# A graph layer and a picked FFN on one core: ScalarE copies the out-weights of each table chunk to a plane of their own before TensorE reads them

### What does this kernel compute?

```python
feat_in = h @ W_in + b_in            # h: 6250 nodes x 256, float32
feat_out = h @ W_out + b_out
a_in = jax.ops.segment_sum(feat_in[src] * iw[:, None], dst, num_segments=N)    # 200000 edges, dst sorted
a_out = jax.ops.segment_sum(feat_out[dst] * ow[:, None], src, num_segments=N)
...
```

### What does the change do?

- ScalarE copies the ow words of a chunk from `t_buf` to a contiguous plane `t_ow` (`take_ow`, 128 partitions x 1024 words for a full chunk), and the out-sum matmuls read `t_ow`. There is one plane, so a copy waits until the out-sums of the chunk before are done.
- A table buffer is free for the next load once the copy, TensorE's turns and VectorE's turns of its chunk are done; the out-sums no longer hold it.
- TensorE turns the slot of chunk k+1 between the out-sums and the in-sums of chunk k (`turn_last`), in the last chunk of a group behind the in-sums.
- The next clearing of the ring is issued by ScalarE behind its last copy of the group, and no longer behind the copy of the in-sums.
- Space: `rel_hotT` now shares the buffer of `rel_hot`, so VectorE's two makings of the hot rows wait for other events; `ones` is made a second time for the part behind (hunks left out); the row of zeros that all clears read has 256 words and no longer 392, so a clear is cut into pieces of 1024 bytes and no longer 1568.

```diff
--- before.py
+++ after.py
@@ -101,7 +101,6 @@
 
         fixed = Cut(work, WORK)
         ident = fixed.take(P)
-        ones = fixed.take(P)
         col_b = fixed.take(P // 2).bitcast(bf16)
         number = fixed.take(WC)
         rel = fixed.take(SLOTS)
@@ -110,7 +109,7 @@
         needg_i = fixed.take(NG).bitcast(i32)
         flags = fixed.take(8)
         disorder = flags[:, 5:6].bitcast(i32)
-        ZW = 392
+        ZW = 256
         zero = fixed.take(ZW)
         assert 2 * NPAD % ZW == 0
         zero_b = zero.bitcast(bf16)
...
@@ -214,12 +214,14 @@
 
         dense = Cut(work, WORK, WORDS_FIXED)
         t_buf = [dense.take(SG * CB * P * 2).rearrange("p (i n s) -> p i n s", i=SG, s=2) for _ in range(TBUF)]
+        t_ow = dense.take(SG * CB * P).rearrange("p (i n) -> p i n", i=SG)
         t_iw = [dense.take(CB * SG * P).rearrange("p (b i r) -> p b i r", b=CB, i=SG) for _ in range(2)]
         Q = 32
         stage = dense.take(SG * D).rearrange("p (i d) -> p i d", i=SG)
         fo_t = stage
         rel_hot = dense.take(SG * P).rearrange("p (i n) -> p i n", i=SG)
-        rel_hotT = dense.take(SG * P)
+
+        rel_hotT = rel_hot.rearrange("p i n -> p (i n)")
         f_rows = dense.take(SG * D).rearrange("p (i d) -> p i d", i=SG)
 
 
...
@@ -363,6 +366,7 @@
         rows_landed = sem("rows_landed")
         tt_ready = sem("tt_ready")
         tr_done = sem("tr_done")
+        ow_ready = sem("ow_ready")
         last_ready = sem("last_ready")
         aout_done = sem("aout_done")
         aout_added = sem("aout_added")
@@ -495,7 +499,8 @@
                 for ch in range(CHUNKS):
                     k, n = j * CHUNKS + ch, blocks_in[ch] * P
                     if k >= TBUF:
-                        sp.wait_ge(aout_done, k - TBUF + 1)
+                        sp.wait_ge(ow_ready, k - TBUF + 1)
+                        sp.wait_ge(tr_done, k - TBUF + 1)
                         sp.wait_ge(tt_ready, k - TBUF + 1)
                     sp.dma_start(t_buf[k % TBUF][:, :, 0:n, :].rearrange("p i n s -> p i (n s)"),
                                  ring_rows[at:at + SG * P, ch * CB * P * 2:(ch * CB * P + n) * 2].rearrange(
...
@@ -783,6 +789,12 @@
                     act.wait_ge(frow_psum, 2 * j)
                 nc.scalar.activation(rel_hotT, banks[6][:, :], ACT.Copy).then_inc(hotT_ready, 1)
 
+            def clear_again(j):
+                if j < (SLOTS - RING) // SG:
+                    act.wait_ge(zeroed, 16 * (RING + j))
+                    act.dma_start(ring_rows[j * SG * P:(j + 1) * SG * P, :].rearrange("(p i) (b n) -> p (i b) n", p=P, n=ZW),
+                                  zero.unsqueeze(1).to_broadcast([P, SG * 2 * NPAD // ZW, ZW])).then_inc(zeroed, 16)
+
             def take_acc(j):
                 act.wait_ge(ain_done, NS[j + 1])
                 if j + 1 < NG:
@@ -790,10 +802,6 @@
                 for k in range(2):
                     nc.scalar.activation(stage[:, 2 * k:2 * k + 2, :].rearrange("p i d -> p (i d)"), banks[4 + k][:, :],
                                          ACT.Copy).then_inc(acc_ready, 1)
-                if j < (SLOTS - RING) // SG:
-                    act.wait_ge(zeroed, 16 * (RING + j))
-                    act.dma_start(ring_rows[j * SG * P:(j + 1) * SG * P, :].rearrange("(p i) (b n) -> p (i b) n", p=P, n=ZW),
-                                  zero.unsqueeze(1).to_broadcast([P, SG * 2 * NPAD // ZW, ZW])).then_inc(zeroed, 16)
 
             def take_f_rows(j):
                 if j:
@@ -803,8 +811,16 @@
                     nc.scalar.activation(f_rows[:, 2 * k:2 * k + 2, :].rearrange("p i d -> p (i d)"), banks[7 - k][:, :],
                                          ACT.Copy).then_inc(frow_ready, 1)
 
+            def take_ow(k):
+                n = blocks_in[k % CHUNKS] * P
+                act.wait_ge(t_in[k % TBUF], 16 * (k // TBUF + 1))
+                if k:
+                    act.wait_ge(aout_done, k)
+                nc.scalar.activation(t_ow[:, :, 0:n], t_buf[k % TBUF][:, :, 0:n, 1], ACT.Copy).then_inc(ow_ready, 1)
+
             take_hotT(0)
             take_f_rows(0)
+            take_ow(0)
             for j in range(NG):
                 for ch in range(CHUNKS):
                     k, nb = j * CHUNKS + ch, blocks_in[ch]
@@ -813,6 +829,10 @@
                         act.wait_ge(ain_done, blocks_before(k - 1))
                     nc.scalar.activation(t_iw[k % 2][:, 0:nb, TURN, :], banks[k % 2][:, 0:nb * P].rearrange("p (b r) -> p b r", r=P),
                                          ACT.Copy).then_inc(last_ready, 1)
+                    if ch + 1 == CHUNKS:
+                        clear_again(j)
+                    if k + 1 < NG * CHUNKS:
+                        take_ow(k + 1)
                     if ch == HOTT_AT and j + 1 < NG:
                         take_hotT(j + 1)
                 if j + 1 < NG:
@@ -1174,9 +1194,9 @@
                     if ch == MERGE_AT + 1 and j:
                         merge(j - 1)
                     if ch == HOT_AT and j + 1 < NG:
-                        hot_rows(j + 1, (merge_psum, 2 * j))
+                        hot_rows(j + 1, (merge_psum, 2 * j) if j else (frow_psum, 2))
                     if ch == HOT_AGAIN_AT:
-                        hot_rows(j, (hotT_psum, j + 2) if j + 1 < NG else (merge_psum, 2 * j))
+                        hot_rows(j, (frow_psum, 2 * (j + 2)) if j + 1 < NG else (merge_psum, 2 * j))
             merge(NG - 1)
             v.wait_ge(merge_added, 2 * SG * NG)
             v.wait_ge(aout_added, NG * CHUNKS)
...
@@ -1478,6 +1498,14 @@
                                  start=True, stop=True)
                     ins.then_inc(frow_psum, 1)
 
+            def turn_last(k):
+                pe.wait_ge(t_in[k % TBUF], 16 * (k // TBUF + 1))
+                if k >= 2:
+                    pe.wait_ge(last_ready, k - 1)
+                for b in range(blocks_in[k % CHUNKS]):
+                    ins = tr(banks[k % 2][:, b * P:(b + 1) * P], t_buf[k % TBUF][:, TURN, b * P:(b + 1) * P, 0], ident)
+                ins.then_inc(tr_done, 1)
+
             def merge(j):
                 pe.wait_ge(acc_ready, 2 * (j + 1))
                 pe.wait_ge(hot_ready, min(2 * j + 3, 2 * NG))
@@ -1498,22 +1526,20 @@
             for j in range(NG):
                 for ch in range(CHUNKS):
                     k, nb = j * CHUNKS + ch, blocks_in[ch]
-                    t = t_buf[k % TBUF]
-                    pe.wait_ge(t_in[k % TBUF], 16 * (k // TBUF + 1))
-                    if k >= 2:
-                        pe.wait_ge(last_ready, k - 1)
-                    for b in range(nb):
-                        ins = tr(banks[k % 2][:, b * P:(b + 1) * P], t[:, TURN, b * P:(b + 1) * P, 0], ident)
-                    ins.then_inc(tr_done, 1)
+                    if k == 0:
+                        turn_last(0)
                     if ch == 0:
                         pe.wait_ge(frow_ready, 2 * (j + 1))
                     if k >= AB:
                         pe.wait_ge(aout_added, k - AB + 1)
+                    pe.wait_ge(ow_ready, k + 1)
                     for f in range(2):
                         for i in range(SG):
                             ins = mm(banks[2 + k % AB][:, f * D:f * D + nb * P], f_rows[:, i, f * P:(f + 1) * P],
-                                     t[:, i, 0:nb * P, 1], start=i == 0, stop=i == SG - 1)
+                                     t_ow[:, i, 0:nb * P], start=i == 0, stop=i == SG - 1)
                     ins.then_inc(aout_done, 1)
+                    if k + 1 < NG * CHUNKS and ch + 1 < CHUNKS:
+                        turn_last(k + 1)
                     if ch == 0:
                         if j:
                             pe.wait_ge(acc_ready, 2 * j)
@@ -1527,6 +1553,8 @@
                             ins = mm(banks[4 + i // 2][:, i % 2 * D:(i % 2 + 1) * D], t_iw[k % 2][:, b, i, :],
                                      f_in[:, ch * CB + b, :], start=False, stop=last and i % 2 == 1)
                         ins.then_inc(ain_done, 1)
+                    if k + 1 < NG * CHUNKS and ch + 1 == CHUNKS:
+                        turn_last(k + 1)
                     if ch == MERGE_AT and j:
                         merge(j - 1)
                     if ch == HOTT_AT and j + 1 < NG:
...
```

More of the change, by code:

```diff
@@ L127, in gnn_ffn @@
         upper = first.take(P)
+        ones = first.take(P)
         w_io = first.take(2 * 2 * D).rearrange("p (k n) -> p k n", k=2)
@@ L244, in gnn_ffn @@
         upper_2 = post.take(P)
+        ones_2 = post.take(P)
         minus_half = post.take(BT)
@@ L619, in _ @@
                                base=0, channel_multiplier=-1).then_inc(search_const, 1)
+            pool.memset(ones_2, 1.0).then_inc(search_const, 1)
             pool.memset(minus_half, -0.5).then_inc(search_const, 1)
@@ L625, in _ @@
                     pool.memset(steps[:, r, k:k + 1], (k + 1) << low).then_inc(search_const, 1)
-            pool.wait_ge(search_const, 3 + sum(ways))
```

(11 more changed lines are left out.)

### What does the profiler show before the change?

The page is one execution under the profiler, slowest core; times in us unless marked ns, Lnnn a source line. Parts: engine busy times, 40 slices in busy tenths (PEclk is TensorE's granted clock), DMA queues, the critical chain, the costliest instruction groups (busy, mean ns, idle before and its releaser), DMA issues.

```text
span 3810.8 us, 52402 instructions
## 1 busy us (share of the span) xinstructions
PE 3359.7 (88%) x17573; PEld 2584.6 (68%) x17648; DVE 3065.8 (80%) x8229; ACT 559.7 (15%) x1278; POOL 1827.8 (48%) x1796
## 2 busy tenths in 40 slices
PE   2476878699499999999999969999999999999398
PEld 1253434278388888888888858888888888544266
DVE  6889998988398989898998949989898999666611
ACT  1364444400000000000000000000000000111021
POOL 1778877877777777777777710000000000233222
PEclk7587888599799999999999989999999999999599
DMA  9999999553956978788744584444444444433011
GB/s 312 345 334 324 334 324 330 184 167 117 339 160 234 325 248 307 267 288 285 273 145 145 142 81 144 144 144 144 144 142 141 141 136 144 139 121 120 32 34 22
DMA packets 515237, 752.67 MB, mean 198 GB/s; under 512 B 63466, under 2 KB 351712, under 8 KB 514968
## 3 DMA queue, kind: packets, MB, share of 16 engines
q1 hardware_dynamic: 340808, 576.31, 47.2%
q10 hardware_dynamic: 118992, 164.80, 12.4%
q0 software_dynamic: 55168, 8.19, 2.2%
HBM read 378.16 MB, written 371.01 MB: 197 GB/s over the span
## 4 chain that ended last, share of the span: by engine, by line
PE 63%; POOL 16%; issue 9%; DMA 8%; DVE 2%; SPq 1%; POOLq 1%; ACTq 0%; ACT 0%; DVEq 0%
PE bank L1514 28%; PE bank L1527 26%; POOL edge_table L612 13%; DMA edge_table<-work 6%; PE bank L1600 2%; PE bank L1618 2%; DMA work<-edge_table 2%; PE bank L1506 2%; POOL fin L634 1%; POOL fin L642 1%; PE bank L1491 1%; POOLq L606 1%; SPq L466 1%; PE bank L1477 1%; POOL fin L649 0%
## 5 line engine op out<-in xcount | busy, mean ns | idle before, releaser
L1153 DVE STREAM_TRANSPOSE work<-work 32x192 f32<-32x192 f32 (+1 forms) x5200 | 1910.2, 367 | 313.9 <-DMA work<-edge_table 123.8
L612 POOL DMA_INDIRECT edge_table<-payload,index x1568 | 1647.3, 1051 | 576.5 <-issue 542.8
L1514 PE MATMUL bank<-work 128*128 128x256 f32 (+1 forms) x5200 | 1233.4, 389 | 0.0
L1527 PE MATMUL bank<-fin,work 128*128 128x256 f32 x5096 | 1152.6, 379 | 2.8 <-DVE work L1153 2.8
L1514 PEld LDWEIGHTS bank<-work 128*128 128x128 f32 x5200 | 957.8, 192 | 177.8
L1527 PEld LDWEIGHTS bank<-fin,work 128*128 128x128 f32 x5096 | 965.0, 190 | 145.7 <-DVE work L1153 4.5
L1021 DVE TENSOR_SCALAR work<-work,aout 128x512 bf16<-128x512 f32 (+3 forms) x1568 | 497.1, 394 | 54.2 <-PE bank L1387 50.9
L616 POOL MEMSET fin<- 128x128 f32 x1 | 0.2, 206 | 1012.4 <-DVE work L1183 1012.4
L814 ACT ACTIVATE work<-bank 128x256 f32<-128x256 f32 (+1 forms) x325 | 124.2, 382 | 2223.1 <-PE bank L1506 2214.4
L1387 PEld LDWEIGHTS bank<-aout,work 128*128 128x128 bf16 x3920 | 143.7, 101 | 336.8 <-DVE work L1021 289.5
L1387 PE MATMUL bank<-aout,work 128*128 128x6 bf16 x3920 | 162.7, 168 | 179.7 <-DVE work L1021 178.5
(11 more groups left out here) (257 smaller groups left out, 1778.2 us busy)
## 6 DMA issues: line engine op xcount, KB each, us to landing
work<-edge_table SPq DMA_DIRECT2D x312, 1024.0 KB
edge_table<-work SPq DMA_DIRECT2D x32, 6272.0 KB, 43.2
edge_table<-work ACTq DMA_DIRECT2D x5, 25088.0 KB, 113.5
edge_table<-payload,index POOLq DMA_INDIRECT x1568
work<-feat_out_table SPq DMA_DIRECT2D x52, 128.0 KB
work<-edge_table SPq DMA_DIRECT2D x13, 512.0 KB
h_table<-ain ACTq DMA_DIRECT2D x7, 896.0 KB
hT_table<-work ACTq DMA_DIRECT2D x49, 128.0 KB
```

The source lines that it names most:

```text
L612: pool.indirect_dma_start(table, bass.IndirectOffsetOnAxis(index[:, t:t + 1], 0), payload[:, t, :], None).then_inc(landed[i], 16)
L1153: ins = nc.vector.transpose(t_iw[k % 2][s * Q:(s + 1) * Q, 0:nb, 0:TURN, q * Q:(q + 1) * Q].rearrange("p b i r -> p i b r"), t_buf[k % TBU ...
L1514: ins = mm(banks[2 + k % AB][:, f * D:f * D + nb * P], f_rows[:, i, f * P:(f + 1) * P], t[:, i, 0:nb * P, 1], start=i == 0, stop=i == SG - 1)
L1527: ins = mm(banks[4 + i // 2][:, i % 2 * D:(i % 2 + 1) * D], t_iw[k % 2][:, b, i, :], f_in[:, ch * CB + b, :], start=False, stop=last and i ...
```

### What were the times without the change?

| What | Value |
|---|---|
| device time, median of 3 runs (range) | 3792.74 us (3788.55 to 3807.05) |
| the profiled execution: its time, its span | 3812.56 us, 3810.8 us |
| granted TensorE clock, mean of the span | 0.924 |
| busy, share of the span: PE, DVE, ACT, POOL | 88%, 80%, 15%, 48% |
| chain that ended last: PE L1514, PE L1527, POOL L612 | 28%, 26%, 13% |
| stretch of 2400 to 2700 us: PE, DVE, ACT busy | 299.94, 270.01, 18.78 us of 300 |
| the same stretch: granted clock, DMA share | 1.00, 0.44 |
| 0 to 700 us, 32 clears of a slot of 6272 KB: median from issue to landing | 43.2 us |

### What was predicted before the run?

TensorE was taken to bound the dense part, busy 299.94 of 300 us. Removing the stride saves 63 us, group starts lose 4 us: 59 us less, forecast 3735 us, range 3710 to 3785 us.

### Faster or slower?

Change in run time: -1.4%.

| | before | after |
|---|---|---|
| device time, median of 4 runs each | 3799.89 us | 3746.59 us |
| range | 3788.55 to 3809.04 us | 3741.96 to 3750.9 us |
| the profiled execution: its span | 3810.8 us | 3740.2 us |
| granted TensorE clock, mean of the span | 0.924 | 0.938 |

The ratio is 0.9861, with a 95% interval of 0.9826 to 0.9896: 53 us less by the medians, 40 to 66 us by the interval.

A forecast was written before the change was run, and what follows sets the result against it.

The forecast's parts named there:

- TensorE bounds the dense part, so its time per chunk is the kernel's time: Dense part, 2400 to 2700 us: TensorE busy 299.94 of 300 us, a full chunk costing 7.35 us; no chance given.
- The 0.22 us between out-sums and in-sums is the stride's, 63 us in all: Out-sums read every second word, 0.22 us more a chunk than the in-sums; the copy removes it, 288 x 0.22 = 63 us.
- What group 0 saves is lost in the wait for group 1's rows: Group 0: its saving counts nothing, since group 1 waits 53.0 us for the scattered rows; only the other 12 groups count.
- The copy, estimated at 1.0 us, hides behind the in-sums: ScalarE's new copy of 1024 words, 1.0 us, lies off the path, with 3.45 us of in-sums to hide in.
- 0.3 us lost at each group's start, 4 us in all, as the copy stands ahead of the two copies of f_rows: Group starts: copy and two f_rows copies (2 x 0.6 us) meet a short last chunk; 0.3 us lost, 4 us over 12 groups.
- TensorE's turns at another place cost nothing: TensorE's turns, 0.23 us of a full chunk; the prediction names no cost for moving them.
- Earlier loads win 1 or 2 us: DMA waits: earlier loads may win 1 or 2 us of the remaining 29 us.
- The shorter pieces of the clears are harmless: Clears of the ring: shorter pieces held harmless, as the clears end ahead of need; no size given.
- The path to a slower kernel that was named: Stride not the cause, half a microsecond of handing over in each of 300 chunks: about 3940 us; no chance given.

### Why was the prediction right, and where its terms were off?

Forecast were 3735 us, 59 us less, with a range of 3710 to 3785 us; measured were 3746.59 us, 53 us less.

The main cause of the measured gain is the stride of TensorE's moving operand. With contiguous words read in place from the same buffer, with no copy and nothing else changed, a chunk's 16 out-sum matmuls fell from 3.67 to 3.46 us and the kernel took 0.984 of the time before. With the copy and all the rest kept but the stride put back they were at 3.67 us again and the kernel took 1.0055 of the time before.

- **TensorE bounds the dense part, so its time per chunk is the kernel's time.** Right. A group is 25 chunks, 24 of them full, and there are 13 groups. Between 2500 and 2800 us TensorE is busy for 299.89 us before and 299.62 us after. A group without waits for loads shortened from 184.46 to 180.28 us, and the 12 groups behind group 0 give 12 x 4.18 = 50 us of the 53 us between the medians.
- **The 0.22 us between out-sums and in-sums is the stride's, 63 us in all.** Right, in cause and size. The stride alone removed took 5.18 us from each group, 62 us over 12. The other direction agrees: in-sums made to read every second word of a tile that nobody else touches rose from 3.45 to 3.63 us, and the kernel took 1.0136 of the time. A shared buffer isn't the cause: VectorE reads the same buffer in the run with contiguous words in place. Why the out-sums lose 0.21 us by the stride and the in-sums 0.18 us wasn't separated. The Trainium skill, page "Advanced Engine Details and Errata", section "SBUF Cachelines", has lines of 16 bytes and wants at least two hits on a line for full performance. The traces agree with the large step: one word from each 16 bytes took 7.25 us for the in-sums' 16 matmuls, 2.1 times the 3.45 us of contiguous ones. They differ on the small one: two words from each 16 bytes should be free by it, and cost 0.18 to 0.21 us a chunk; the measurement decides, and by the page alone the change would have won nothing. The Trainium skill, page "SBUF — State Buffer", section "Who interferes with whom", says that TensorE's reads never wait for another engine; the contiguous reads from VectorE's buffer, 3.46 us beside 3.47 us from a plane of their own, agree.
- **What group 0 saves is lost in the wait for group 1's rows.** Borne out as far as it can be read. TensorE waited for the rows 53.0 us before the change and 36.4 us after it, so it was early in both; group 1 began once the rows had landed and its first load, 10 to 11 us, had come. The time at which those rows land moves from trace to trace: group 1 started at 1017.01, 1022.94 and 1007.53 us in three kernels with the preparation of the kernel before, and at 997.42, 1004.83 and 1026.46 us in three with that of the changed one. The 19.6 us by which it started earlier in the changed kernel's trace is of that size, so it isn't counted as a gain; it is why the two traces differ by 70.6 us and the medians by 53 us.
- **The copy, estimated at 1.0 us, hides behind the in-sums.** Right in the main, though it takes 1.15 us: in the steady full chunks TensorE doesn't wait for it. But the change isn't quite free there: 11 full chunks take 78.69 us, and 78.49 us with contiguous words in place and no copy. These 0.20 us are 5 us over the 288 full chunks of 12 groups, which the forecast put at nothing. With the turns moved ahead of both sums the 11 chunks took 78.62 us, so about a third of it is the turns' new place; whether the rest is the copy that runs beside the sums or the plane wasn't separated.
- **0.3 us lost at each group's start, 4 us in all, as the copy stands ahead of the two copies of f_rows.** Right in the wait, mis-sized in what it costs. The idle time is 0.33 us, but the group's first out-sums, which then begin on an idle TensorE, also take 3.73 us in the chain and not 3.47 us. In the kernel with contiguous words in place neither was lost. Together that is 0.6 us a group, 7 us in all.
- **TensorE's turns at another place cost nothing.** That had been taken for granted, and it missed 4 us: moved ahead of both sums, a group takes 179.91 us and not 180.28 us. A little under half of that lies in the 24 full chunks, and the rest at the group's start, where two more turns fill the wait for f_rows; so it is part of the 5 and the 7 us above. The sum should have been 62 - 7 - 5 = 50 us and not 59 us.
- **Earlier loads win 1 or 2 us.** Not seen. The group with the waits behind the last scatters takes 42.1 us more than the others before and 41.8 us after; in the traces of five other kernels this was 41 to 48 us, so a gain of 1 or 2 us couldn't be told there.
- **The shorter pieces of the clears are harmless.** Not settled. With the shorter row of zeros alone the DMA engines moved 315 GB/s in place of 325 to 329 between 300 and 700 us, the groups ran as before, group 1 started 7 us earlier than before, and the ratio was 1.0022 (0.9995 to 1.005). The kernel with the stride put back took 21 us more than before (11 to 31 us), of which its groups explain 8 us. Its one trace is 22.5 us longer than the one of the kernel before, and the rest there is a start of group 1 that came 9.5 us later and 4.5 us more in the group that waits for loads. Whether the clears are behind that, or chance, wasn't separated.

The path to a slower kernel that was named, a stride that costs nothing and half a microsecond of handing over in each chunk, is excluded by the same numbers: the out-sums fell from 3.67 to 3.47 us, and TensorE is busy for 299.62 of 300 us.

### What carries over to other kernels?

When two groups of matmuls of the same form differ in mean time and one reads its moving operand with a step, the difference, taken per chunk in the chain of waits and multiplied by the chunks on the path, is what a contiguous operand gave back here: 0.22 us x 288 = 63 us stood for the measured 62 us. Let an idle engine make the contiguous copy, but look where its queue already holds something that TensorE waits for; here the copy stood ahead of f_rows at each group's start and took back 7 us, as TensorE lost time not only in the wait but in the work behind it. Gains ahead of a wait for another engine don't count, and the point where that wait ends should be compared between several traces before a difference of some 20 us is put down to the change.

### What did the runs show of the hardware?

A float32 matmul whose moving operand takes every second word costs 5 to 6% more time (16 of them 3.63 to 3.67 us against 3.45 us), one that takes every fourth word 2.1 times as much (7.25 us). A row of zeros of 1024 bytes in place of 1568 as the source of large clears lowered the DMA rate from between 325 and 329 GB/s to 315 GB/s, at a busy share of the DMA engines of 0.97 to 0.99. A run of 16 matmuls that starts on an idle TensorE took 3.73 us in the chain, against 3.47 us for one that follows other work. After a wait of 53.0 us, in which the granted clock was 0.51 (the level of 1.2 GHz), 16 matmuls took 6.21 us in place of 3.67 us; it was 0.69 in that stretch of 10 us and 1.00 (2.4 GHz) in the one behind it.
